# Softmax division moved behind the values in the 8-feature attentions of a four-layer decoder kernel

### What does this kernel compute?

```python
Q = (c_q @ W_uq).reshape(B, S, 16, 8)
scores = einsum('bqhd,bkhd->bhqk', Q, K) / sqrt(8)
attn = softmax(scores, axis=-1)
out = einsum('bhqk,bkhd->bqhd', attn, V).reshape(B, S, 128)
return out @ W_o              # A2: returns out + xn, with no output matrix
```

### Which lines change?

In A0, X0, A2 and X3 the exponents are transposed undivided. The row sums, reciprocals and multiplications ahead of the transpose go, for these 64 items of 80; A3 keeps them. The value tile gets columns of ones (set by GpSimd), so that the value product gives 16 features and 2 sums for each pair of heads. The product is made in token layout, for two items at once: the transposed exponents, 64 columns, are the weights and 18 columns of values and ones stream. VectorE then takes the reciprocals of the 16 sums of each token and multiplies the 128x128 tile out of PSUM. For A0, X0 and X3 the result is transposed once more (steps `ot`) ahead of the output matrix; in A2 GpSimd adds it to `x`, and the residual `xn` is turned to tokens in a step of its own. The transpose of an item comes one step earlier, the transposed tile is copied back over `pr`, and the fills stand at other steps.

```diff
-            if 0 <= n - 3 < len(items):
+            if 0 <= n - 3 < len(items) and items[n - 3][0] == A3:
                 out.append(("turn",) + items[n - 3])
...
+            if 0 <= n - 2 < len(items) and items[n - 2][0] != A3:
+                out.append(("turn",) + items[n - 2])
...
-                out.append(("val", a, b))
+                if a == A3 or b % 2:
+                    out.append(("val", a, b))
+                if a not in (A2, A3) and b % HB == HB // 2 - 1:
+                    out.append(("ot", a, b // HB, 0))
...
-                    r = b % 2
-                    for b2 in range(2):
-                        for hh in range(2):
-                            for jj in range(2):
-                                i = 2 * r + jj
-                                m = mm(tb[32 * i:32 * i + 32, S * b2:S * b2 + S], vq[:, b - r + b2, 64 * i + 16 * hh:64 * i + 16 * hh + 32],
-                                       pt[:, (2 * b2 + jj) * P + S * hh:(2 * b2 + jj) * P + S * hh + S], hh == 0, hh == 1)
+                    for r in range(2):
+                        pt = pr[:, (g - 1 + r) % 4, :]
+                        for jj in range(2):
+                            for hh in range(2):
+                                n = 4 * r + 2 * jj + hh
+                                for b2 in range(2):
+                                    m = mm(tb[64 * b2:64 * b2 + 64, 18 * n:18 * n + 18],
+                                           pt[:, (2 * b2 + jj) * P + S * hh:(2 * b2 + jj) * P + S * hh + S],
+                                           vq[:, b - 1 + b2, 32 * n:32 * n + 18])
                 m.then_inc(valued, 1)
...
-                    pe.wait_ge(normed, g + 1)
+                    if a == A3:
+                        pe.wait_ge(normed, SUMMED[a, b] + 1)
+                    else:
+                        pe.wait_ge(exped, g + 1)
...
+                elif kind == "ot":
+                    a, c, part = args
+                    u = new(("ot", a, c, part))
+                    for i in range(2):
+                        t = HT * c + 2 * part + i
+                        freed(pe, ("T", a, 2 * t + 1))
+                        m = nc.tensor.transpose(u[:, i * P:(i + 1) * P], oT[:, t * P:(t + 1) * P], A("ident"))
+                    m.then_inc(unit_full, 1)
...
+                elif kind == "val" and args[0] != A3:
+                    a, b = args
+                    t, key = b // 2, ("T", a, b)
+                    dve.wait_ge(valued, nth("val", a, b) + 1)
+                    u = tbank(key)[:, :]
+                    link(v.reciprocal(rcv[:, t % 2, :].rearrange("p (n k) -> p n k", n=8), spread(u[:, 16:], [[18, 8], [1, 2]])))
+                    free(v.tensor_tensor(spread(oT[:, t * P:], [[16, 8], [8, 2], [1, DH]]), spread(u, [[18, 8], [8, 2], [1, DH]]),
+                                         spread(rcv[:, t % 2, :], [[2, 8], [1, 2], [0, DH]]), ALU.mult), key)
```

More of the change, by code:

```diff
@@ L102 @@
 NF = {1: F1 // P, 2: F2 // P}
-AFTER = {1: ("o", A0), 2: ("o", X0), 3: ("f0",), 4: ("cv",), 5: ("o1", 1), 8: ("o2",), 9: ("o1", 2), 13: ("o", X3)}
+AFTER = {1: ("o", A0), 2: ("o", X0), 3: ("f0",), 4: ("cv",), 5: ("o1", 1), 9: ("o1", 2), 13: ("o", X3)}
 EPS = {7: 1e-6}
@@ L113 @@
 PLACES = {
-    "A0 input, half 1": [0, 1],
+    "A0 input, half 1": [0, 0],
     "A0 queries keys values, half 1": [2, 3, 4],
[L116 to L124, removed]
@@ L125 @@
-    "M1 first splits": [30, 31, 33],
-    "small L0 L1, half 1 begins": [34, 35, 36, 37, 39, 40, 41, 42, 43, 44, 45, 46],
+    "taps, bias, low rank": [5, 5, 7, 9],
+    "M1 first weights": [18],
+    "X0 keys 0": [5, 6],
+    "A0 output, X0 queries 0": [11, 13, 13, 14, 14, 15],
+    "X0 values 0": [10],
+    "X0 keys 1": [12, 15],
+    "A0 output, X0 queries 1": [18, 18, 20, 21, 22, 22],
+    "X0 values 1": [17],
+    "small L0 L1, half 0": [26, 26, 27, 28, 29, 30, 31, 31, 32, 33, 34, 35, 36, 39, 39, 40, 41, 42, 43, 44, 45, 45],
@@ L127 @@
+    "M1 first splits": [28, 29, 33],
+    "small L0 L1, half 1 begins": [34, 34, 35, 36, 37, 39, 40, 41, 42, 43, 44, 45, 46],
     "M1 gates, half 0": [1],
-    "small L0 L1, half 1 goes on": [3, 4, 5, 6, 7, 8, 10, 10, 11, 12, 13],
-    "padding mask": [5],
+    "small L0 L1, half 1 goes on": [3, 4, 5, 7, 8, 9, 12, 12, 13, 14, 15],
+    "padding mask": [9],
     "M1 gates, half 1": [1],
[3 rows of a table removed]
-    "M2 first splits": [14, 19, 19],
-    "small L2, half 1 begins": [18, 19, 20, 21, 23, 24],
[3 rows of a table removed]
[3 rows of a table added]
+    "M2 first splits": [13, 16, 16],
@@ L139 @@
+    "small L2, half 1 begins": [17, 18, 19, 19, 22, 22],
[3 rows of a table added]
     "M2 gates, half 1": [1, 2, 3],
[1 row of a table removed]
[1 row of a table added]
     "A3 input, quarter 0": [8, 8, 9, 9, 9, 9, 10, 10, 10, 11, 11, 12, 12, 12],
[2 rows of a table removed]
-    "key mask": [1],
[2 rows of a table added]
+    "key mask": [0],
     "A3 input, quarter 2": [3, 3, 4, 4, 4, 4, 5, 5, 5, 6, 6, 7, 7, 7],
     "A3 input, quarter 3": [7, 7, 7, 7, 7, 7, 8, 8, 8, 9, 9, 10, 10, 10],
-    "X3 clear values 0": [9, 11],
+    "X3 clear values 0": [10, 11],
     "A3 output, X3 input, half 0": [11, 12, 13, 14, 15, 16],
-    "X3 clear values 1": [13, 14],
@@ L150 @@
[L150 to L155, removed]
+    "X3 clear values 1": [15, 18],
+    "A3 output, X3 input, half 1": [19, 20, 20, 21, 22, 24],
+    "last norm, half 0": [26, 26, 27, 29, 30, 32],
+    "last gates 0": [33],
+    "last norm, half 1": [36, 36, 36],
+    "last pair 2": [38],
+    "last pair 3": [38],
     "last pair 4": [38],
-    "last sums": [39],
+    "last sums": [38],
@@ L182, in attend @@
                 out.append(("S",) + items[n])
+            if 0 <= n - 2 < len(items) and items[n - 2][0] != A3:
+                out.append(("turn",) + items[n - 2])
             cur = items[n - 1] if 1 <= n <= len(items) else None
-            prev = items[n - 2] if 2 <= n <= len(items) + 1 else None
+            prev = items[n - 2] if 2 <= n <= len(items) + 1 and items[n - 2][0] == A3 else None
             if cur or prev:
@@ L213, in small1 @@
     def small1(c):
-        return ([[("o", X0, c)]] + ln(2, c) + [[("bias", 2, c), ("f0", c)]] + ln(3, c)
+        return ([[("ot", X0, c, 1)], [("o", X0, c)]] + ln(2, c) + [[("bias", 2, c), ("f0", c)]] + ln(3, c)
                 + [[("conv", c, i)] for i in range(2 * (c + 1))] + [[("cv", c)]]
@@ L218, in small2 @@
     def small2(c):
-        return ([[("o2", c)]] + ln(8, c) + [[("qkv1", 2, c)], [("s2", c)], [("p2", c)], [("o1", 2, c)]]
+        return ([[]] + ln(8, c) + [[("qkv1", 2, c)], [("s2", c)], [("p2", c)], [("o1", 2, c)]]
                 + ln(9, c, False) + ln(10, c) + [[("ysplit", 2, c)]])
@@ L243, in make_schedule @@
         place(fills, f"X0 keys {c}", [[("k", X0, c)], [("spread", X0, c)]])
-        place(fills, f"A0 output, X0 queries {c}", [[("o", A0, c)], *ln(1, c), [("bias", 1, c), ("q", X0, c)]])
+        place(fills, f"A0 output, X0 queries {c}", [[("ot", A0, c, 1)], [("o", A0, c)], *ln(1, c), [("bias", 1, c), ("q", X0, c)]])
         place(fills, f"X0 values {c}", [[("v", X0, c)]])
@@ L247, in make_schedule @@
     place(fills, "M1 first splits", [[("split", 1, 0)], [], [("split", 1, 1)]])
-    place(fills, "small L0 L1, half 1 begins", small1(1)[:CUT1])
+    place(fills, "small L0 L1, half 1 begins", small1(1)[:CUT1 + 1])
     attend([(A0, b) for b in range(B)] + [(X0, b) for b in range(B)], fills)
@@ L253, in make_schedule @@
     place(fills, "M1 gates, half 0", [[("gate", 1, 0)]])
-    place(fills, "small L0 L1, half 1 goes on", small1(1)[CUT1:])
+    place(fills, "small L0 L1, half 1 goes on", small1(1)[CUT1 + 1:])
     place(fills, "padding mask", [[("pad_setup",)]])
@@ L259, in make_schedule @@
     place(fills, "A2 input, half 0", ln(6, 0, False) + ln(7, 0) + project(A2, 0))
+    fills.setdefault(PLACES["A2 input, half 0"][-1], []).append(("xn", 0))
     experts(1, 1, fills)
@@ L263, in make_schedule @@
     place(fills, "A2 input, half 1", ln(6, 1, False) + ln(7, 1) + project(A2, 1))
+    fills.setdefault(PLACES["A2 input, half 1"][-1], []).append(("xn", 1))
     place(fills, "small L2, half 0", small2(0))
@@ L288, in make_schedule @@
         place(fills, f"A3 output, X3 input, half {c}", [*ln(12, c), [("bias", 12, c), ("k", X3, c)], [("q", X3, c), ("spread", X3, c)], [("v", X3, c)]])
-    place(fills, "last norm, half 0", [[("o", X3, 0)], *ln(13, 0, False), [("quant", 0)], [("xq", 0)]])
+    place(fills, "last norm, half 0", [[("ot", X3, 0, 1)], [("o", X3, 0)], *ln(13, 0, False), [("quant", 0)], [("xq", 0)]])
     gate_up3 = lambda p: [("gu3", 2 * p), ("gu3", 2 * p + 1)]
@@ L293, in make_schedule @@
     place(fills, "last gates 0", [gate_up3(0)])
-    place(fills, "last norm, half 1", [[("o", X3, 1), ("stats", 13, 1), ("hid3", 0)],
+    place(fills, "last norm, half 1", [[("ot", X3, 1, 1)], [("o", X3, 1), ("stats", 13, 1), ("hid3", 0)],
```

(100 more changed lines are left out.)

### What did one profiled run look like?

How to read it: one execution, slowest core, us unless ns; L and a number is a source line. 1 busy time by engine, 2 the same in 40 slices (tenths; PEclk the granted TensorE clock), 3 DMA queues, 4 the chain that set the end, 5 groups by cost and what they waited for, 6 DMA issues and landing times. The chain is left out here.

```text
span 764.3 us, 12782 instructions
## 1 busy us (share of the span) xinstructions
PE 602.2 (79%) x4900; PEld 459.8 (60%) x4900; DVE 513.6 (67%) x1280; ACT 329.6 (43%) x622; POOL 234.8 (31%) x177
## 2 busy tenths in 40 slices
PE   4757787664999978676999989897989778876744
PEld 1435454443788765454888968685877557654422
DVE  5457776668767677754784473949457697567675
ACT  2444554431534426452433344353354443445536
POOL 3113333421223213433132232533125364233200
PEclk9977999856999988886999999899999899999755
DMA  9002000000122220010122213343013310000000
GB/s 329 37 1 83 2 1 1 1 2 0 42 67 80 63 110 2 2 42 0 42 83 83 84 42 103 94 119 70 1 27 87 72 40 2 2 1 1 1 1 27
DMA packets 17729, 35.31 MB, mean 46 GB/s; under 512 B 1795, under 2 KB 12678, under 8 KB 17414
## 3 DMA queue, kind: packets, MB, share of 16 engines
q1 hardware_dynamic: 17670, 34.50, 15.2%
HBM read 25.58 MB, written 0.52 MB: 34 GB/s over the span
## 5 line engine op out<-in xcount | busy, mean ns | idle before, releaser
L579 PE MATMUL score<-parts 128*128 128x512 f32 x576 | 160.4, 416 | 7.6 <-DVE pr L1212 3.1
L1512 POOL TENSOR_TENSOR pr<-pr,rc 128x512 f32<-128x512 f32 x80 | 83.4, 1042 | 196.5 <-DVE rc L944 196.5
L1212 DVE TENSOR_TENSOR pr<-score,pT 128x512 f32<-128x512 f32 x96 | 65.7, 688 | 84.7 <-ACT pT L1435 84.5
L579 PEld LDWEIGHTS score<-parts 128*128 128x128 f32 x576 | 105.1, 196 | 27.6 <-DVE pr L1212 3.1
L1435 ACT ACTIVATE pT<-score 128x512 f32<-128x512 f32 x96 | 57.0, 596 | 148.8 <-PE score L579 147.1
L1528 POOL TENSOR_TENSOR parts<-moe,parts 128x512 fp32r<-128x512 f32 (+1 forms) x32 | 60.4, 1886 | 171.3 <-ACT parts L1423 171.3
L579 PEld LDWEIGHTS ptb<-moe,pr 128*128 128x128 f32 x768 | 100.6, 195 | 8.5 <-issue 2.5
L579 PE MATMUL ptb<-moe,pr 128*128 128x128 f32 x768 | 102.5, 279 | 0.0
L1366 ACT ACTIVATE pr<-pr 128x512 f32<-128x512 f32 x80 | 50.4, 630 | 103.3 <-DVE pr L949 103.1
L579 PE MATMUL ptb<-pT,vb 128*32 128x64 f32 (+1 forms) x1280 | 58.0, 242 | 34.7 <-ACT pT L1361 34.7
L717 PE MATMUL ptb<-sA,pr 128*128 128x128 f32 x320 | 57.7, 310 | 34.4 <-POOL pr L1512 34.4
(11 more groups left out here) (206 smaller groups left out, 898.0 us busy)
## 6 DMA issues: line engine op xcount, KB each, us to landing
moe<-in_w SPq DMA_DIRECT2D x16, 768.0 KB, 4.4
vb<-km SPq DMA_DIRECT2D x64, 128.0 KB, 2.4
moe<-in_w SPq DMA_DIRECT2D x16, 384.0 KB, 3.2
moe<-in_w3qkv SPq DMA_DIRECT2D x1, 1536.0 KB, 6.1
sB<-in_packB SPq DMA_DIRECT2D x1, 1024.5 KB, 8.1
sA<-in_packA SPq DMA_DIRECT2D x1, 899.5 KB, 5.1
km<-in_wf SPq DMA_DIRECT2D x1, 768.0 KB, 4.3
x<-in_x SPq DMA_DIRECT2D x2, 256.0 KB, 4.2
```

The lines of the kernel that those rows point to most:

```text
L579: return nc.tensor.matmul(o, l, r, start=first, stop=last, **kw)
L1212: v.tensor_tensor(pr[:, k % 4, :], score[2 * (k % 2) + 1][:, :], sg[:, k % 2, :], ALU.mult)\
L1512: p_.tensor_tensor(p3, p3, spread(rc[:, g % 4, :], [[1, 8], [0, S]]), ALU.mult).then_inc(normed, 1)
```

### How long did it take before?

| | before |
|---|---|
| median of 3 runs | 773.79 us (772.75 to 776.56) |
| the profiled execution | 766.16 us, span 764.3 us |
| PE busy | 602.2 us (79%) |
| VectorE (DVE) busy | 513.6 us (67%) |
| ScalarE (ACT) busy | 329.6 us (43%) |
| GpSimd (POOL) busy | 234.8 us (31%) |
| mean granted TensorE clock | 0.886 |

### Faster or slower?

Faster: a run takes 3.0% less time than it did.

| | before | after |
|---|---|---|
| median of 4 runs | 773.27 us | 751.00 us (743.01 to 754.15) |
| ratio to before | | 0.9702, 95% interval 0.9609 to 0.9795 |
| profiled execution, its span | 766.16 us, 764.3 us | 754.15 us, 752.4 us |
| PE busy | 602.2 us | 611.5 us |
| VectorE busy | 513.6 us | 478.5 us |

The traces are therefore read for who works and who waits; what a part is worth is read from ratios of timed runs. Ratios are taken over fast runs against runs of the kernel before made beside them, so they need not equal the quotient of two medians.

The account below looks back on a forecast made before the run. Neither VectorE nor PE was taken as full; in-order turns of VectorE, ScalarE and PE set the pace. Of 38 us saved on VectorE, 29 us counted, with shorter latency paying for additions: 745 us, range 728 to 764.

Parts of the forecast that it names:

- The rival, the multiplication in the chain: Changed stretches: GpSimd loses 64 multiplications of 1.04 us, each between exponent and transpose; no separate gain or chance given.
- What VectorE loses: VectorE, 64 items: 0.87 us removed and 0.27 us added per item, net 0.60 us, 38 us in all.
- The 4 to 5 us for an item: Three changed stretches: in-order turns of VectorE, ScalarE and PE set the pace, roughly 4 to 5 us per item.
- How much of it lies on the path: Three changed stretches: VectorE is busy about 70%, so three quarters of its 38 us, 29 us, count.
- Shorter latency against added work: Changed stretches: shorter latency pays for added transposes (some 7 us of PE) and new steps ahead of the output matrix.
- The way to a slower kernel: PE value matmuls: doubled weight columns might double their time, adding 49 us, ending near 790 us; slower given 0.07.

### Why the time was right, and which term was mis-sized

**The main cause.** The change is faster because the row sums and reciprocals of 64 items are no longer made on VectorE ahead of the transpose. In the kernel before, leaving out only these, with GpSimd's multiplication still in every chain, gave 745.6 us, 0.9688 of the time before (0.9599 to 0.9777). Leaving out GpSimd's multiplications as well gave 0.9592, one point more and not clear of noise. The whole change gave 0.9702.

**The rival, the multiplication in the chain.** It is a smaller part. Leaving out the multiplications alone, with every sum still made, gave 755.4 us, 0.9817 (0.9733 to 0.9901); its four runs are all slower than the four without sums and reciprocals. The parts are worth 3.1% and 1.8% alone and 4.1% together; whether they overlap lies within the noise.

**Re-placed fills.** With the fills at their old steps the changed kernel took 756.2 us, 0.9735 (0.9634 to 0.9835), no difference from 0.9702 that can be measured.

**What VectorE loses.** The prediction counted 0.60 us per item, 38 us over 64 items. The groups of the two traces give 38.2: sums 54.4 to 10.9 us, reciprocals 15.3 to 3.1, and 17.5 us added; VectorE's busy total fell by 35.1, from 513.6 to 478.5. This step held, with two small errors that cancel: the added reciprocal took 0.26 us, not 0.19, and the multiplication 0.29, not 0.35. The 4 to 5 us for an item was rough (the three stretches give 5.3, 3.7 and 4.2), but no term hung on it.

**How much of it lies on the path.** Here the term was mis-sized. The prediction put three quarters of the 38 us, 29 us, on the path; the medians moved by 22.3 us, from 773.27 to 751.00, which is 0.59 of the 38 (the interval of the ratio allows 16 to 30 us, so the total alone would not show a miss). What shows it is the price of VectorE's time alone. With 53 us of sums and reciprocals put back on VectorE, where no other engine waited for them, the changed kernel went from 0.9702 to 0.9890, that is 14.5 us, 0.27 us for each us (0.09 to 0.46) and not 0.75. By this price, an estimate, 38 us of VectorE's time are worth some 10 us of the 22. In the kernel before, the same work stood in the chain to the transpose too, and there taking 56 us away brought 24 us, 0.43 for each us (0.31 to 0.55). So one price stood for two things, the time and the place in the chain, and that the total came near is in part luck. How the gain divides between the two is open, as the intervals overlap.

**Shorter latency against added work.** The prediction let the one pay for the other. The removal alone gave 0.9592 and the whole change 0.9702, so what is added (32 reciprocals and multiplications, 24 transposes and their copies, waits for value products) costs about 8.5 us. Leaving out the multiplication once the sums are gone brought about 7 us. The two are near each other, as the prediction had it, but neither is clear of noise, so that they cancel is not shown. One likely part of the added cost is a new wait: VectorE stood idle 58.6 us over the kernel ahead of its reciprocals, until the value product came, once with the next score tile ready for 1.7 us (scores done at 676.49, VectorE free for them only behind the reciprocal that began at 678.17). Against it stands a wait that the prediction did not name: TensorE idled 33.4 us for ScalarE's copy ahead of the value products before, 42.7 us in the old order without the division, and 0.7 us in the new order, where the transpose comes a step earlier. What either wait is worth was not isolated.

**The way to a slower kernel.** The prediction feared that value matmuls with twice the weight columns would take twice as long and add 49 us to TensorE. They took less: 42.2 us over the kernel against 48.8, and for a pair 1.11 us against 2 x 0.64 us, at the same clock. Weight loads of 64 columns followed each other every 32 ns, those of 32 columns every 30 ns.

### What carries over to other kernels?

When work is taken off an engine that is 70% busy in an in-order pipeline, price its occupancy and its place in the chain apart: here the first was worth about 0.27 us per us in the changed kernel, and the two together about 0.43 in the kernel before, with a spread on both that only more runs would narrow. A sum that rides along in a matrix product was worth having here, and a division after that product touches far fewer elements: 128x128 per pair of items here, where two tiles of 128x512 were multiplied before. Where the new operation waits for a late engine, look at what stands behind it in the same queue.

### What did the runs show that was not expected?

**A multiplication costs by where it stands.** Taken out of the old schedule, GpSimd's 1.04 us per item were worth 1.8%, 14 us, and TensorE's wait moved on to ScalarE's copy ahead of the value products (33.4 us before, 49.1 without the multiplications). Put into the new one, between the exponent and a transposition that comes one step earlier, a multiplication by one cost 5.9 points (0.9702 to 1.0293), 46 us (36 to 55 by the two intervals), two thirds of the 67.4 us that GpSimd spent on it; TensorE's wait ahead of the transposes went from 37.0 to 61.0 us. The new schedule has little slack there. Whether the multiplication would be cheap again with the transposition at its old step was not tried.

**The granted clock moves with the run, not only with the kernel.** In X3 it was 0.76 over 62.6 us after and 0.89 over the 59.7 us between the same marks before, though TensorE was busy for 80% and 76% of it; X3 is the one changed attention that is longer in the trace after. With the fills at their old steps the changed kernel passed X3 in 58.4 us at 0.85. Four runs of the changed kernel had mean clocks of 0.873, 0.880, 0.890 and 0.893 and took 754.2, 751.7, 750.3 and 743.0 us. One trace of each kernel, 12.0 us apart, would have told half of the gain.
